# Part of the first-half products moved into the load phase, in an eight-core linear-attention kernel

## The chip, the cores and the metric

The kernel runs on the 8 cores of one Trainium2 chip, one image on each core. The time of a run is the device time of the slowest core, in microseconds (us). The profile is of one execution; its rows are those of the slowest core, core 4 here.

## What the kernel must compute

Each of 8 images has 256 channels of 128 x 128 pixels. With `gn` a group norm over 32 groups of channels (statistics over all pixels) and `ln` a layer norm, cut to what matters:

```python
xs  = tokens(gn(x))                      # 16384 tokens of 256 channels
q   = (xs + pos) @ Wq.T + bq             # pos: fixed sine position table
k   = ln((xs + pos) @ Wk.T + bk) * gK + bK     # over each of 8 heads of 32
v   = ln(xs @ Wv.T + bv) * gV + bV
S   = einsum('hnd,hne->hde', k, v) / 16384     # one 32x32 matrix per head
out = ln(2 * einsum('hnd,hde->hne', q, S)) * g_ln + b_ln
return x + image(out)
```

No token can be projected before the group norm of its channels is known, and nothing of `out` before `S`, a sum over all tokens, is complete.

## The kernel before

**Layout.** The channels are two halves of 128 (`c` = 0, 1), the partitions. The image is 32 groups of 512 pixels (`GROUPS`); a group is four tiles of 128 pixels and two pairs, so there are 64 pairs (`PAIRS`). The whole image stays in SBUF (`xr`), and a group's data are later replaced in place by a float16 high part (`hi`) and a low part (`lo`) of the normalised values. A projection of one tile and one half (`project`, L1147) is three float16 matmuls of 496 columns: high by `wkv_hi`, high by `wkv_lo`, low by `wkv_hi`. The 496 columns are k and v in a rotated basis with 31 numbers per head.

**Load phase.** SyncE loads setup data (`setup`, weights, `cst`), then the first half's groups and the second half's, in the sizes of `_loads` (L69), eight loads outstanding. VectorE takes each group's statistics (`half_stats`, L449). To shorten the end, it aggregates the first `FIRST_PART[c]` groups early (`aggregate_part`, L466) and puts the result in place of one entry (`place_part`, L473); `group_mean` (L457) aggregates that and the rest. TensorE averages over a group's channels (`group_norm_sums`, L1138), VectorE and ScalarE make the scale and shift. Setup work runs meanwhile: POOL makes `lmat` and `lvt` (L983), TensorE turns the weights, and the wait for `lmat_ready` stands ahead of its next products.

Once the first half's statistics are known, its first `EARLY` groups are treated while the second half still loads: ScalarE normalises four tiles (L800) and casts them (`high_first`, L811), POOL makes the low part (`early_low`, L1018); the groups in `POOL_EARLY` are normalised by POOL. TensorE then multiplies the first half of pairs 0 to 2, as many as there are PSUM places (`KVPS` = 3). Ahead of the second half's statistics it runs triples of matmuls without use (`keep_clock`, L1133), one for each group in `WARM`.

**Middle stage, 64 pairs.** Every engine runs a fixed order, in order:

- TensorE (`project_pair`, L1157): pair p waits for the first half's low part (`wait_first_half`), for `lo1_ready` of its group, and for the evacuation of pair p - 3; then two tiles of six matmuls. From pair 8 on, at every fourth pair and between its two tiles, it computes the scores of four older pairs, p - 8 to p - 5 (`scores`, L1174), which wait for their scaled values.
- VectorE (`phase1_pair`, L590): evacuates pair p, adding a table (`evacuate`, L539), inverts the deviations of pair p - 2, sums the squares of pair p - 1.
- ScalarE (`phase1_group`, L867): per group, two squares, two deviations, normalising and casting the second half of group g + 2, and three tiles of the first half of later groups (`late_tiles`, L243; `LATE` = 3), with a cast when a group is complete.
- POOL (L1070): per group, scaling the values of two pairs (`scale_v`, L1030), the low part of the second half of group g + 2 (`low_second`, L1022) and a late first-half low part (`late_low`, L1026).
- SyncE (L389): a table of a row pair for each pair, in four places; the table of pair p is asked for after the evacuation of pair p - 4.

```python
for g in range(GROUPS):
    p = 2 * g
    if g > 0:
        scale_v(p - 2)
    if 1 <= g < GROUPS - 2:
        low_second(g + 2)
    if g > 0:
        scale_v(p - 1)
    if late_group(g) is not None:
        late_low(late_group(g))
```

**Then** the small matrices are mixed (`mix`, `mix_matrix`, L1287), and a second pass of 32 groups multiplies all tokens again, normalises, turns back, adds a reloaded image and stores.

## Time and profile before

| what | us |
|---|---|
| median of 3 runs | 377.29 |
| lowest run | 376.19 |
| highest run | 421.72 |
| the profiled execution's own time | 376.66 |
| its span, first to last instruction, core 4 | 374.5 |
| spans of the 8 cores | 372.0 to 374.5 |

Rows give a start and a duration in us from the start of the span. PE is TensorE, DVE VectorE, ACT ScalarE, SP SyncE. A matmul's own duration overlaps the next one's; its cost is the distance of two starts. "x3" is the number of instructions merged in a row, and "[0.53 <-DMA ...]" is how long the engine had stood idle and what ended that.

### The profile page before, as it was taken

Reading aid. Unit: us, or ns where it says so; the run is one execution under the profiler, and the core shown is the slowest. Engines: PE = TensorE matmul, PEld = TensorE weight load, DVE = VectorE, ACT = ScalarE, POOL = GpSimd, SP = SyncE. Lnnn points to the kernel's source line nnn. Section 1 sums busy time; section 2 is a strip of 40 time slices with the busy share of each in tenths; the row PEclk is TensorE's granted clock in tenths of the full one; section 3 lists DMA queues with packets and bytes.
Section 4 is the critical chain, followed back from the end, with each engine's and each line's share of the span. In section 5 each row is a group of like instructions: output and inputs, shape, how many; then the busy total and the mean of one; then the engine's idle time right before and its main releaser. Section 6 shows DMA issues by size and latency. Waiting matters only on the chain.

```text
span 374.5 us, 10021 instructions; the slowest of 8 cores (372.0 to 374.5 us)
## 1 busy us (share of the span) xinstructions
PE 328.8 (88%) x3964; PEld 215.7 (58%) x3964; DVE 312.0 (83%) x705; ACT 292.3 (78%) x587; POOL 243.8 (65%) x269
## 2 busy tenths in 40 slices
PE   2502268999899999999999999989999999999994
PEld 2501123454455545555455555468999999999992
DVE  0789887999788988889988889867888888988985
ACT  1025796899799888989889767433899999999994
POOL 2524487389687887878778766520466766766794
PEclk9965586999999999999999999989999999999999
DMA  7999996376635243434442354586499999999446
GB/s 201 317 353 325 318 317 222 67 90 110 92 83 105 90 85 86 100 91 89 100 90 83 87 107 83 144 178 218 121 298 296 301 300 307 290 318 291 183 171 224
DMA packets 30926, 68.61 MB, mean 183 GB/s; under 512 B 2560, under 2 KB 11264, under 8 KB 29600
## 3 DMA queue, kind: packets, MB, share of 16 engines
q1 hardware_dynamic: 30832, 67.85, 65.5%
q8 instruction: 31, 0.51, 0.5%
q14 instruction: 15, 0.12, 0.1%
q0 software_dynamic: 48, 0.13, 0.1%
HBM read 51.06 MB, written 16.90 MB: 181 GB/s over the span
## 4 chain that ended last, share of the span: by engine, by line
PE 76%; DMA 15%; DVE 4%; ACT 1%; issue 1%; SPq 1%; POOL 0%; DVEq 0%; ACTq 0%; POOLq 0%
DMA x_image<-x_dram 15%; PE ps L1151 14%; PE ps L1152 13%; PE ps L1155 13%; PE ps L1234 7%; PE ps L1215 7%; PE ps L1217 7%; PE ps L1216 7%; PE ps L1183 5%; PE ps L1136 1%; DVE ssum L568 1%; PE ps L1289 1%; SPq L383 1%; DVE kv L547 1%; ACT sq L911 0%
## 5 line engine op out<-in xcount | busy, mean ns | idle before, releaser
L1151 PE MATMUL ps<-wkv_hi,x_image 128*128 128x496 f16 x256 | 96.4, 377 | 6.1 <-POOL x_image L1020 6.1
L1152 PE MATMUL ps<-wkv_lo,x_image 128*128 128x496 f16 x256 | 96.2, 376 | 0.0
L1155 PE MATMUL ps<-wkv_hi,x_image 128*128 128x496 f16 x256 | 96.1, 375 | 0.0
L547 DVE TENSOR_TENSOR kv<-ps,kvtab 128x992 f32<-128x992 f32 x63 | 74.8, 1188 | 19.2 <-PE ps L1155 18.8
L842 ACT ACTIVATE sq<-kv 128x992 f32<-128x992 f32 x63 | 64.9, 1030 | 21.5 <-DVE kv L547 20.0
L568 DVE TENSOR_REDUCE ssum<-sq 128x32 f32<-128x992 f32 x63 | 71.1, 1130 | 0.0
L1036 POOL TENSOR_TENSOR kv<-kv,factor 128x512 f32<-128x512 f32 x63 | 66.0, 1048 | 4.9
L1216 PE MATMUL ps<-sq,x_image 128*128 128x256 f16 x252 | 68.7, 273 | 0.0
L1217 PE MATMUL ps<-sq,x_image 128*128 128x256 f16 x252 | 68.7, 273 | 0.0
L1215 PE MATMUL ps<-sq,x_image 128*128 128x256 f16 x252 | 68.7, 273 | 0.0
L1042 POOL TENSOR_TENSOR x_image<-x_image,kv 128x1024 f32<-128x1024 f32 x22 | 51.9, 2358 | 21.9 <-ACT kv L935 19.1
L911 ACT ACTIVATE sq<-sq,orstd 128x256 f32<-128x256 f32 x124 | 52.9, 497 | 7.6 <-DVE orstd L656 7.6
L455 DVE BATCH_NORM_STATS2 stats<-x_image 128x6 f32<-128x512 f32 x64 | 39.8, 678 | 16.5 <-DMA x_image<-x_dram 16.4
L800 ACT ACTIVATE u<-x_image,rowshift,grstd 128x128 f32<-128x128 f32 x116 | 48.0, 479 | 0.7 <-DVE rowshift L501 0.7
L1024 POOL TENSOR_TENSOR x_image<-u,x_image 128x512 f16<-128x512 f32 x30 | 34.9, 1165 | 18.0 <-ACT x_image L835 18.0
L1151 PEld LDWEIGHTS ps<-wkv_hi,x_image 128*128 128x128 f16 x256 | 25.2, 98 | 34.1 <-issue 7.1
L648 DVE BATCH_NORM_STATS2 obn<-sq 128x6 f32<-128x256 f32 x124 | 43.3, 413 | 0.0
L935 ACT ACTIVATE kv<-ps,cst 128x512 f32<-128x512 f32 x60 | 42.9, 762 | 0.0
L1155 PEld LDWEIGHTS ps<-wkv_hi,x_image 128*128 128x128 f16 x256 | 25.2, 99 | 29.3 <-issue 1.1
L643 DVE TENSOR_TENSOR sq<-ps,sq 128x512 f32<-128x512 f32 x62 | 40.0, 681 | 1.9 <-PE ps L1217 1.9
L1152 PEld LDWEIGHTS ps<-wkv_lo,x_image 128*128 128x128 f16 x256 | 25.2, 98 | 27.2 <-issue 0.8
L1234 PE MATMUL ps<-cst,sq 128*128 128x128 f32 x248 | 32.4, 273 | 0.7 <-ACT sq L911 0.7
(160 smaller groups left out, 472.2 us busy)
## 6 DMA issues: line engine op xcount, KB each, us to landing
x_image<-x_dram SPq DMA_DIRECT2D x35, 512.0 KB, 6.9
kvtab<-vrow_dram SPq DMA_DIRECT2D x64, 248.0 KB, 3.8
y_dram<-x_image SPq DMA_DIRECT2D x22, 512.0 KB, 5.4
x_image<-x_dram SPq DMA_DIRECT2D x10, 1024.0 KB, 19.0
kvtab<-x_dram SPq DMA_DIRECT2D x4, 512.0 KB, 4.6
y_dram<-kvtab SPq DMA_DIRECT2D x4, 512.0 KB, 5.0
kv<-x_dram SPq DMA_DIRECT2D x3, 512.0 KB, 10.2
y_dram<-kv SPq DMA_DIRECT2D x3, 512.0 KB, 5.4
```

The source lines that it names most:

```text
L547: dve.tensor_tensor(halves_of(kept_places(kv[q][:])), halves_of(heads(kv_ps[p % KVPS])), table(p), ALU.add).then_inc(kv_evac, 1)
L568: dve.tensor_reduce(ssum[:, p % KVR, :], squares(p)[:].rearrange("p (h d) -> p h d", d=DK)[:, :, 0:NR], AX.X, ALU.add).then_inc(summed, 1)
L842: act.activation(squares(p)[:].rearrange("p (h d) -> p h d", d=DK)[:, :, 0:NR], kv[p % KVR][:].rearrange("p t (h d) -> p (t h) d", d=DK)[: ...
L911: ins = act.activation(z[i][:, t, :], z[i][:, t, :], ACT.Copy, scale=orstd[:, i, t:t + 1])
L1036: pool.tensor_tensor(v, v, factor_of(p).unsqueeze(3).broadcast_to([P, 2, HEADS, DK]), ALU.mult).then_inc(scaled, 1)
L1151: pe.matmul(out, hi(c, g)[:, px], wkv_hi[:, c, :], start=c == 0, stop=False)
L1152: pe.matmul(out, hi(c, g)[:, px], wkv_lo[:, c, :], start=False, stop=False)
L1155: return pe.matmul(out, lo(c, g)[:, px], wkv_hi[:, c, :], start=False, stop=c == CH - 1)
L1215: pe.matmul(out, hi(c, g)[:, px], m_hi[:, c, :], start=c == 0, stop=False)
L1216: pe.matmul(out, hi(c, g)[:, px], m_lo[:, c, :], start=False, stop=False)
L1217: mm = pe.matmul(out, lo(c, g)[:, px], m_hi[:, c, :], start=False, stop=c == CH - 1 and not in_psum(g, t))
L1234: mm = pe.transpose(t_ps[i][:, c, t * W:(t + 1) * W], z[i][:, t, c * P:(c + 1) * P], ident)
```

## The change

- The first-half products of pairs 3 to 5 (`FRONT`) move ahead of the second half's statistics. They go through two spare PSUM banks; ScalarE copies each tile to the pair's own place in SBUF (`kv`), between its early groups 6 to 8; POOL adds the table to them (`add_table`), ahead of its loop over groups; VectorE's evacuation of those pairs adds what lies there in place of the table.
- Ten early groups in place of 13, two of them normalised by POOL in place of three. In the first 16 groups of the middle stage ScalarE treats four late tiles per group, afterwards three.
- The second half is normalised, cast and split a group sooner: group g + 3 during group g, from group 0 on.
- Three warm-up triples in place of seven, and behind the copies. VectorE's early aggregation of the second half covers 16 groups in place of 24.
- Loads of the second half: five of four groups and five of two, in place of three and nine.
- Less setup data: `lone` is replaced by eight small copies of the bias on POOL, and `wqt` is made on the chip by two transposes and a ScalarE copy.
- In the mix, the two products of the first matrix come first.

```diff
 LQ = 8
-EARLY = 13
+EARLY = 10
 LATE = 3
-POOL_EARLY = (3, 7, 11)
-FIRST_PART = (28, 24)
-WARM = range(18, 32, 2)
+POOL_EARLY = (3, 7)
+FRONT = range(3, 6)
+FIRST_PART = (28, 16)
+WARM = range(26, 32, 2)
...
-    sizes = [[4] * 7 + [2, 1, 1], [4] * 3 + [2] * 9 + [1, 1]]
+    sizes = [[4] * 7 + [2, 1, 1], [4] * 5 + [2] * 5 + [1, 1]]
     return [(c, sum(sizes[c][:i]), size) for c in range(CH) for i, size in enumerate(sizes[c])]
...
-SETUP, NSETUP = _columns([("lrot", P), ("lone", P), ("wq", CH * C)])
-KEPT, NKEPT = _columns([("wqt", C), ("pos", P), ("cols", 9 * CH), ("unit", P + 1), ("blk8", P)])
+SETUP, NSETUP = _columns([("lrot", P), ("wq", CH * C)])
+KEPT, NKEPT = _columns([("pos", P), ("cols", 9 * CH), ("unit", P + 1), ("blk8", P)])
...
         lmat = sq[1][:, 0:256].rearrange("p (j d) -> p j d", j=CH)
-        lone_g = sq[1][:, 256:512].rearrange("p (j d) -> p j d", j=CH)
         bias_c = sq[1][:, 512:512 + KV]
         lvt = sq[0][:, 0:256].rearrange("p (j d) -> p j d", j=CH)
-        lone_gv = sq[0][:, 256:512].rearrange("p (j d) -> p j d", j=CH)
+        wqt = sq[0][:, 256:512]
         kvpos = u1[0][:, 0:KV]
...
         gn_ps = ps[:, 4, 0:2 * CH]
+        wqt_ps = ps[:, 3, 0:C]
         turned_ps = ps[:, 0:2, 0:KV]
...
+        front_ps = [ps[:, 5, 0:KV], ps[:, 4, 0:KV]]
...
-            tiles = [(EARLY + k // GTILES, k % GTILES) for k in range(LATE * g, LATE * (g + 1))]
+            first, end = (LATE * n + min(n, GROUPS // 2) for n in (g, g + 1))
+            tiles = [(EARLY + k // GTILES, k % GTILES) for k in range(first, end)]
             return [(n, t) for n, t in tiles if n < GROUPS]
...
             return setup[:, slice(*SETUP[name])]
-        unit, pos, wqt, lrot = (param(n) for n in ("unit", "pos", "wqt", "lrot"))
+        unit, pos, lrot = (param(n) for n in ("unit", "pos", "lrot"))
         ident = unit[:, 0:P]
...
                 dve.wait_ge(kv_proj, p + 1)
-                dve.wait_ge(tab_loaded[p % TABR], (p // TABR + 1) * 16)
+                if p in FRONT:
+                    dve.wait_ge(half_tabled, p - FRONT[0] + 1)
+                else:
+                    dve.wait_ge(tab_loaded[p % TABR], (p // TABR + 1) * 16)
                 if p >= KVR:
...
                     dve.wait_ge(scored, p - KVR + 1)
-                dve.tensor_tensor(halves_of(kept_places(kv[q][:])), halves_of(heads(kv_ps[p % KVPS])), table(p), ALU.add).then_inc(kv_evac, 1)
+                added = halves_of(kept_places(kv[q][:])) if p in FRONT else table(p)
+                dve.tensor_tensor(halves_of(kept_places(kv[q][:])), halves_of(heads(kv_ps[p % KVPS])), added, ALU.add).then_inc(kv_evac, 1)
...
+            act.wait_ge(wq_turned, 1)
+            act.copy(wqt, wqt_ps).then_inc(wqt_ready, 1)
             act.wait_ge(setup_pe, 1)
...
                 late = late_group(g)
-                more = 1 <= g < GROUPS - 2
+                more = g < GROUPS - 3
                 if g == GROUPS - 1:
...
                 if more:
-                    normalise_second(g + 2)
+                    normalise_second(g + 3)
                 if g > 0:
...
                 if more:
-                    high_second(g + 2)
+                    high_second(g + 3)
                 square(p + 1)
...
                 high_first(g)
+                for n in range(2 * (g - 6), 2 * (g - 5)) if 6 <= g < 9 else []:
+                    act.wait_ge(half_proj, n + 1)
+                    act.copy(kept_places(kv[FRONT[n // 2]][:, n % 2:n % 2 + 1, :]), heads(front_ps[n % 2].unsqueeze(1))
+                             ).then_inc(half_copied, 1)
             group_std(1)
...
-            for out, one, gain, bias in ((lmat, lone_g, 0, 1), (lvt, lone_gv, 5, 6)):
+            for out, gain in ((lmat, 0), (lvt, 5)):
                 for j in range(CH):
-                    pool.tensor_scalar(one[:, j, :], param("lone"), cols[:, bias, j:j + 1], None, ALU.mult)
                     ins = pool.tensor_scalar(out[:, j, :], lrot, cols[:, gain, j:j + 1], None, ALU.mult)
             link(ins)
-            pool.tensor_tensor(lmat, lmat, lone_g, ALU.add)
-            pool.tensor_tensor(lvt, lvt, lone_gv, ALU.add).then_inc(lmat_ready, 1)
+            for out, bias in ((lmat, 1), (lvt, 6)):
+                for h in range(P // DK):
+                    own = slice(h * DK, (h + 1) * DK)
+                    ins = pool.tensor_copy(out[own, :, (h + 1) * DK - 1], cols[own, bias, :])
+            ins.then_inc(lmat_ready, 1)
             pool.wait_ge(max_ready, 1)
...
                     early_normalise(g + 3)
+            def add_table(p):
+                pool.wait_ge(half_copied, 2 * (p - FRONT[0] + 1))
+                pool.wait_ge(tab_loaded[p % TABR], (p // TABR + 1) * 16)
+                halves = halves_of(kept_places(kv[p % KVR][:]))
+                pool.tensor_tensor(halves, halves, table(p), ALU.add).then_inc(half_tabled, 1)
...
             low_second(2)
+            for p in FRONT:
+                add_table(p)
             for g in range(GROUPS):
...
                     scale_v(p - 2)
-                if 1 <= g < GROUPS - 2:
-                    low_second(g + 2)
+                if g < GROUPS - 3:
+                    low_second(g + 3)
                 if g > 0:
...
             pe.wait_ge(kept_loaded, 16)
+            for j in range(CH):
+                mm = pe.transpose(wqt_ps[:, j * P:(j + 1) * P], wq_in[:, j, P:2 * P], ident)
+            mm.then_inc(wq_turned, 1)
             for i in range(2 * CH):
...
                 pe.matmul(bias_ps[:, at], bias.broadcast_to([P, P]), turn, start=True, stop=True)
+            pe.wait_ge(wqt_ready, 1)
             for j in range(CH):
...
-            def project(p, t, c, low_follows=False):
...
-                g, out = p // 2, kv_ps[p % KVPS][:, t, :]
+            def project(p, t, c, low_follows=False, into=None):
...
+                g, out = p // 2, kv_ps[p % KVPS][:, t, :] if into is None else into
                 px = slice((2 * (p % 2) + t) * W, (2 * (p % 2) + t + 1) * W)
-                pe.matmul(out, hi(c, g)[:, px], wkv_hi[:, c, :], start=c == 0, stop=False)
+                pe.matmul(out, hi(c, g)[:, px], wkv_hi[:, c, :], start=c == 0 or p in FRONT, stop=False)
                 pe.matmul(out, hi(c, g)[:, px], wkv_lo[:, c, :], start=False, stop=False)
...
                     pe.wait_ge(lo1_first, 1)
-                return pe.matmul(out, lo(c, g)[:, px], wkv_hi[:, c, :], start=False, stop=c == CH - 1)
+                return pe.matmul(out, lo(c, g)[:, px], wkv_hi[:, c, :], start=False, stop=c == CH - 1 or p in FRONT)
...
                 for t in range(2):
-                    for c in range(CH):
+                    for c in range(CH) if p not in FRONT else [1]:
                         mm = project(p, t, c)
...
+            for n in range(2 * len(FRONT)):
+                p, t = FRONT[n // 2], n % 2
+                if n % 4 == 0 or n == 2:
+                    wait_first_half(pe, p // 2)
+                if n >= 2:
+                    pe.wait_ge(half_copied, n - 1)
+                project(p, t, 0, into=front_ps[n % 2]).then_inc(half_proj, 1)
+            pe.wait_ge(half_copied, 2 * len(FRONT))
             for g in WARM:
...
             pe.wait_ge(mix_dve, 2)
-            for m in range(2):
-                mix_matrix(m, 0)
+            mix_matrix(0, 0)
             pe.wait_ge(copied_act, 2)
-            for m in range(2):
-                mix_matrix(m, 1).then_inc(mix_pe, 1)
+            mix_matrix(0, 1).then_inc(mix_pe, 1)
+            mix_matrix(1, 0)
+            mix_matrix(1, 1).then_inc(mix_pe, 1)
             mix_matrix(2, 0)
```

## Rows read from the trace of the kernel before

**Rows 1.** The page's chain that ended last: share of the span by engine.

```profile
PE 76%; DMA 15%; DVE 4%; ACT 1%; issue 1%; SPq 1%; POOL 0%; DVEq 0%; ACTq 0%; POOLq 0%
```

**Rows 2.** Busy time by stage; behind the engines PEclk, DMA share, GB/s.

```profile
5.00:59.40 54.40, 22.16 (x84) 12.96 (x84) 42.30 (x89) 28.76 (x65) 28.13 (x47) 0.72 1.00 320
65.50:243.10 177.60, 176.62 (x2548) 89.51 (x2549) 157.03 (x192) 152.76 (x283) 132.60 (x172) 1.00 0.47 94
```

**Rows 3.** The same view, while loads of four and of two groups ran.

```profile
20.00:38.00 18.00, 2.61 (x7) 1.70 (x7) 16.09 (x37) 8.07 (x14) 6.88 (x16) 0.55 1.00 337
44.00:56.00 12.00, 8.43 (x27) 2.83 (x27) 10.34 (x18) 12.00 (x30) 9.89 (x12) 0.78 0.99 320
```

**Rows 4.** Timeline of VectorE, the second half's two aggregations: start, duration, instruction.

```profile
55.53 0.80 DVE L471 BATCH_NORM_AGGREGATE mv_part<-stats 128x2 f32<-128x144 f32 x1
...
61.84 0.38 DVE L464 BATCH_NORM_AGGREGATE mv<-stats 128x2 f32<-128x51 f32 x1
```

**Rows 5.** Timeline of ScalarE in the load phase.

```profile
30.11 0.57 ACT L782 COPY u<-ps 128x496 f32<-128x496 f32 x1 [0.57 <-PE ps L1131]
...
39.60 3.19 ACT L800 ACTIVATE u<-x_image,rowshift,grstd 128x128 f32<-128x128 f32 x8 [0.75 <-DVE rowshift L501]
...
44.75 1.12 ACT L817 CAST x_image<-u 128x512 f16<-128x512 f32 x2
```

**Rows 6.** Timeline of TensorE in the load phase.

```profile
44.68 0.57 PE L1151 MATMUL ps<-wkv_hi,x_image 128*128 128x496 f16 x1 [6.12 <-POOL x_image L1020]
...
54.95 0.80 PE L1136 MATMUL ps<-wkv_hi 128*128 128x496 f16 x3 [1.40 <-DVE stats L455]
...
62.53 0.32 PE L1141 MATMUL ps<-mv,cst 128*128 128x1 f32 x2
```

**Rows 7.** Busy times of two single microseconds, columns as in rows 2.

```profile
49.00:50.00 1.00, 1.00 (x6) 0.48 (x5) 1.00 (x2) 1.00 (x4) 0.17 (x1) 1.00 1.00 360
...
56.00:57.00 1.00, 0.06 (x1) 0.07 (x2) 1.00 (x3) 1.00 (x4) 0.52 (x2) 0.50 1.05 397
```

**Rows 8.** Timeline of POOL at the start of the middle stage.

```profile
72.66 0.22 POOL L1033 TENSOR_TENSOR factor<-rstd 128x16 f32<-128x16 f32 x1 [2.72 <-DVE rstd L574]
...
78.85 0.22 POOL L1033 TENSOR_TENSOR factor<-rstd 128x16 f32<-128x16 f32 x1
...
80.15 1.16 POOL L1024 TENSOR_TENSOR x_image<-u,x_image 128x512 f16<-128x512 f32 x1
81.27 0.22 POOL L1033 TENSOR_TENSOR factor<-rstd 128x16 f32<-128x16 f32 x1
```

**Rows 9.** Table loads of pairs 4 and 5: issue, then time to landing.

```profile
L393 SPq DMA_DIRECT2D kvtab<-vrow_dram x1: 320/320/320, 68.7 to 68.7; - x1
...
DMA to landing us min/median/max: 5.3/5.3/5.3
...
L393 SPq DMA_DIRECT2D kvtab<-vrow_dram x1: 319/319/319, 69.8 to 69.8; - x1
...
DMA to landing us min/median/max: 5.4/5.4/5.4
```

**Rows 10.** POOL: two groups of the page, one instruction of its timeline.

```profile
L1036 POOL TENSOR_TENSOR kv<-kv,factor 128x512 f32<-128x512 f32 x63 | 66.0, 1048 | 4.9
...
L1042 POOL TENSOR_TENSOR x_image<-x_image,kv 128x1024 f32<-128x1024 f32 x22 | 51.9, 2358 | 21.9 <-ACT kv L935 19.1
...
30.76 0.71 POOL L1013 TENSOR_TENSOR kadd<-u,sq 128x248 f32<-128x248 f32 x1 [0.61 <-ACT u L782]
```

**Rows 11.** Timeline: the evacuation of pair 5, the first batch of scores.

```profile
78.52 1.18 DVE L547 TENSOR_TENSOR kv<-ps,kvtab 128x992 f32<-128x992 f32 x1
...
83.21 1.35 PE L1183 MATMUL ps<-kv 128*32 128x32 f32 x128
```

**Rows 12.** Timeline of ScalarE: the late tiles of two groups, one after the other.

```profile
75.68 1.25 ACT L800 ACTIVATE u<-x_image,rowshift,grstd 128x128 f32<-128x128 f32 x3
...
80.85 1.25 ACT L800 ACTIVATE u<-x_image,rowshift,grstd 128x128 f32<-128x128 f32 x3
```

9 lines of the change are left out of this document (5 added, 4 removed).

## The prediction

> **What bounds the kernel now.** I read the page's chain of waits first, then the busy times by stage, then engine by engine the 30 us where the change acts. The chain [rows 1] is 76% TensorE and 15% image loads. By stage [rows 2]: to 59.4 us the DMA engines are full (share 1.00, 320 GB/s) and the loads are the limit; from 65.5 to 243.1 TensorE is busy 176.6 of 177.6 us, so any time that TensorE stands still there is paid in full, and any product taken out of there is gained, if nothing else is late in its place. VectorE, ScalarE and GpSimd (POOL) are at 88, 86 and 75% in that stage, so "in its place" has to be read queue by queue. A matmul of 496 columns costs TensorE 0.21 us there: the stage holds 750 of them and 14 batches of scores at 1.35 us [rows 11], (176.6 - 18.9) / 750; four pairs take 48 x 0.21 + 1.35 = 11.4 us, a group of two pairs 5.71.
>
> **The load phase.** Setup data shrinks by 384 columns (128 of `lone`, 256 of `wqt`), x 4 B x 128 partitions = 196,608 B; at 320 GB/s that is 0.6 us less to load. Two loads of four groups replace four loads of two (8 groups, 2.10 MB): 337 GB/s while the fours ran against 320 while the twos ran [rows 3], 6.55 - 6.22 = 0.3 us. So the data end 0.9 us sooner.
> Against this, a rule speaks for more. Trainium skill, "SBUF — State Buffer", The DMA setup-cost knee: every transfer pays a roughly fixed 2 us, so coalesce. By that alone two loads fewer would be worth up to an estimated 4 us; here the 16 engines are busy at a share of 0.99 in the stretch of the twos [rows 3], with eight loads outstanding, so I take the 0.3.
> After the last group VectorE aggregates what the first part left out: 17 entries (99 numbers) instead of 9 (51). That took 0.38 us for 51 and 0.80 us for 144 [rows 4], so 0.60: +0.2. Net -0.7 us for the mean: it stood at 62.2 and would stand at 61.5.
>
> TensorE must then be free for it. ScalarE's early work sets that, as the warm-up matmuls now stand behind the six copies. It started at 39.6 [rows 5] and now starts 0.6 sooner, 39.0. Until the sixth copy: 32 tiles at 0.39 (eight in 3.19, the last overlapping by a tenth), 12.4; nine casts at 0.51 (two in 1.12, overlapping), 4.6; six copies of 496 columns at about 0.5 (the nearest, 128x496 out of PSUM, is 0.57 alone), 3.0. Sum 59.0. The nine warm-up matmuls for groups 26, 28 and 30 can start only there: at 0.41 us (1.2 GHz) they end at 62.7, at 0.21 (2.4 GHz) at 60.9. The first statistics matmul ran at 62.53 [rows 6]; it comes 0.2 later or 0.7 sooner. Which? Between 51.4 and 55.8 triples of warm-up matmuls with gaps up to 1.40 us ended with the granted clock falling, from 1.00 at 49 us to 0.50 at 56 us [rows 7], the last of those gaps in rows 6. The new order leaves six matmuls, a gap, six, a gap, and nothing for about 2 us ahead of 59.0. I take the half rate: **+0.2**, bounds -1.0 (full rate, and VectorE's 0.80 us aggregation no longer among the last groups) and +1.0 (two more warm-up triples at half rate, 2 x 0.4 extra).
> ScalarE itself gains (three groups fewer) but ends before the statistics in both. POOL's eight setup multiplications and two adds become four multiplications and eight small copies, ahead of matmuls that VectorE's bound maxima follow: the maxima are held by VectorE's own statistics order, so nothing. The two transposes and one ScalarE copy for `wqt` run beside the bias matmuls: nothing. Were that cover gone it is one 0.6 us copy, at 12 us, in a stage that the loads end.
>
> **The products of pairs 3 to 5.** 18 matmuls x 0.21 us = 3.8 us leave TensorE's busy stage. Would they be gained? TensorE can go no further than POOL lets it. In the kernel before POOL was idle for 2.72 us, from 69.9 (end of its low part of group 2) to 72.66 [rows 8]; now three table adds of 992 elements stand there, ahead of everything else in its queue. The third needs the table of pair 5, the second that of pair 4; SyncE loads those only after the evacuations of pairs 1 and 0, issued at 69.8 and 68.7, landing 5.4 and 5.3 us later [rows 9]: 75.2 and 74.0. The price of an add isn't in the trace. By 1048 ns for 512 elements it is 2.03 us, by 2358 ns for 1024 it is 2.28; an upper end is 2.84, from 0.71 us for 248 [rows 10]; a gain is excluded, as the adds only lengthen an in-order queue. I take 2.15, between the two large rows, to which 992 is nearest.
> Then, from starts in rows 8: a low part takes 1.12 (80.15 to 81.27), a value scaling with its factor 1.30 (78.85 to 80.15). Queue now: table 4 at 74.0, two adds 4.3, low part 3 (moved up a group): **79.4**. TensorE needs that low part for pair 6, which it used to start 54 matmuls after 65.5, at 76.8; without the wait it would be there after 36, at 73.0. It stands still for some 6 us, more than the 3.8 us it saved. Go on: late low part 10 (the fourth tile per group puts it here), scaling 0, low 4, scaling 1, late low 11, scaling 2, low 5, scaling 3. From 74.0 it is 4.3 + 5 x 1.12 + 4 x 1.30 = 15.1, so scaling 3 ends at **89.1**; before, at 81.27 + 0.29 + 1.05 = 82.6. TensorE's scores of pairs 0 to 3, in the middle of pair 8, wait for it: from 79.4 pairs 6, 7 and half of 8 take 6.3 us, scores of 0 and 1 are soon done, and scores 3 start at 89.1 and end at 89.4 instead of 84.5 [rows 11]. **+4.9 us**, bounds 4.6 (2.0 an add) and 6.3 (2.84). From there on everything is TensorE-bound as before, 11.42 us for four pairs, so it stays. At the next scores (in pair 12) TensorE wants pair 7 scaled 11.4 us after 89.1, at 100.5; POOL needs for four more scalings and four low parts 9.7 us, 98.8: no second wait.
>
> The clock: TensorE's 6 us without a matmul are more than the gaps after which it fell to 1.2 GHz at 56 us. From 44.68 [rows 6] to 48.8 it ran ten matmuls at half rate before it rose [rows 7]; ten here cost 10 x 0.21 = 2.1 us, and they fall into the 2.4 us that TensorE waits for scaling 3 anyway. Nothing, at that length.
>
> **ScalarE.** Four late tiles per group instead of three for 16 groups, and a cast every group. A group with three tiles and a cast took 5.17 us (75.68 to 80.85 [rows 12]); a fourth adds 0.385: 5.55, below TensorE's 5.71. Nothing on the path; without that cover, 16 times the excess. The normalisation and cast of group 3, put into the first group, delay ScalarE's squares and with them the evacuations by their length, an estimated 1.2 us (like three tiles); TensorE waits for POOL at that time, which covers it. Without POOL's wait it would be what TensorE meets next, 1.2 us of the 3.8 saved.
>
> **The mix.** The same six matmuls in another order, all ahead of the warm-up matmul and the second pass on TensorE's queue: nothing.
>
> **Sum.** +0.2 + 4.9 = +5.1 us. The profiled execution took 376.66 us (span 374.5 and 2.2 around it), so 381.8 by its clock; the median shown is 377.29, 0.6 above, so I predict **382.4 us**.
>
> **Rivals.**
> (a) POOL's adds don't gate, chance 0.10. For it: POOL had that idle gap of 2.72 us [rows 8] and is 75% busy in the stage. Against: the tables' landing. Even at no cost per add, table 5 at 75.2 and 10.8 us of queue give scaling 3 at 86.0. It needs scaling 3 by 82.0, so tables some 4 us sooner as well. Then evacuations are the limit: pair 8 starts after evacuation 5 (78.52 + 1.18 = 79.7 [rows 11]) instead of 78 matmuls after 65.5 (81.9), -2.2, and -0.7 from the loads: 374.4, not slower.
> (b) ScalarE takes over in the 16 groups of four tiles, 0.07. It decides from 5.71 us a group. At 5.9 it costs 16 x 0.19 = 3.0 more: 385.4. Against: 0.16 us spare by the rows.
> (c) The clock stays down, 0.09. If pairs 6, 7 and half of 8 (30 matmuls) all ran at half rate, 6.2 us, of which 2.4 are covered: +3.8, 386.2. For: the trace's fall after short gaps. Against: its rise after ten matmuls. By the Trainium skill, "TensorE: Matmul & The Clock Gate", HAM oscillation, matmul groups parted by waits can pay this cold start after every wait; rows 7 show it once.
> (d) Fewer loads give more than their rate, 0.03. By the rows that needs DMA engines idle between loads, and their share of 0.99 over 12 us leaves 0.1 us: 382.3. By the figure of the Trainium skill's page it would be 378.4.
> My forecast holds 0.71, with its own range 380.5 to 385.
>
> **Range and chances.** 378.0 to 386.0 leaves out (a), the dearer part of (c) and the ends of the rest, 0.18 or so. A 2% step (7.5 us) is about what a measurement of this kernel can tell from none. Slower by over 2% (384.8): most of (b) and (c) and the forecast's upper end, 0.16. Faster by over 2% (369.7): 0.02, the far end of (a). Within: 0.82.
>
> **What would show it.** Right: TensorE idle 5 to 7 us before the first matmul of pair 6, released by POOL's low part; a shorter wait within the first scores, released by POOL's scaling; POOL busy without a gap from about 74 to 89; adds near 2.15 us; the spacing of later scores still 11.42. Wrong: pair 6 starting by 77, adds that end before 76, ScalarE without idle time from 100 to 140, or the first second-half matmul more than 1 us off 65.6.

## The result, and the profile after

The changed kernel takes 381.72 us in the median of four runs (381.31 to 382.56), the kernel before 376.95 us beside it: a ratio of 1.0118 with an interval of [1.0085, 1.0152], 4.8 us more by the medians, 4.5 by the ratio. The medians, here and below, are of all executions, the ratios of the fast ones alone: in some executions the cores of a die show a lower granted clock and the time is some per cent longer, as in the 421.72 us of the kernel before. The prediction said 382.4 us. The profiled execution took 382.56 us; its slowest core, core 3, has a span of 380.7 us against 374.5 us before. The spans of all cores say that this is not one number:

```profile
core 1: 374.7 us, clock 0.950
...
core 3: 380.7 us, clock 0.944
...
core 6: 374.6 us, clock 0.938
core 7: 379.8 us, clock 0.936
```

Cores 0, 3, 5 and 7 end at about 380, the other four at 374.6 to 376.5. In the other three executions one, three and two cores end above 378 us, not always these. The time is that of the slowest, so two things have to be found: what all eight have more than before, and what four of them have on top.

**All eight.** The timeline of POOL on core 3, from the first table add to the scaling of pair 3:

```profile
69.39 2.12 POOL L1091 TENSOR_TENSOR kv<-kv,kvtab 128x992 f32<-128x992 f32 x1
73.92 4.17 POOL L1091 TENSOR_TENSOR kv<-kv,kvtab 128x992 f32<-128x992 f32 x2 [2.41 <-DMA kvtab<-vrow_dram]
78.05 1.16 POOL L1045 TENSOR_TENSOR x_image<-u,x_image 128x512 f16<-128x512 f32 x1
79.16 1.16 POOL L1049 TENSOR_TENSOR x_image<-u,x_image 128x512 f16<-128x512 f32 x1
...
87.84 1.05 POOL L1057 TENSOR_TENSOR kv<-kv,factor 128x512 f32<-128x512 f32 x1
```

L1091 is the table add, L1045 low part 3, L1049 the late low part, L1057 a scaling, here that of pair 3. POOL waits 2.41 us for the table of pair 4, makes two adds, and only at 79.2 is low part 3 done. The same stretch on TensorE (timeline of core 3, then, behind the dots, the last scores, and at the end one row of core 0):

```profile
79.31 0.57 PE L1184 MATMUL ps<-wkv_hi,x_image 128*128 128x496 f16 x1 [6.30 <-POOL x_image L1045]
...
251.93 0.63 PE L1216 MATMUL ps<-kv 128*32 128x32 f32 x48 [0.84 <-POOL kv L1057]
252.73 0.26 PE L1216 MATMUL ps<-kv 128*32 128x32 f32 x4 [0.17 <-DVE kv L601]
255.61 0.36 PE L1216 MATMUL ps<-kv 128*32 128x32 f32 x12 [2.63 <-issue]
...
89.06 0.46 PE L1216 MATMUL ps<-kv 128*32 128x32 f32 x32 [0.93 <-POOL kv L1057]
```

The first row is pair 6: 6.30 us of standing still, released by POOL's low part (3.84 to 6.55 us on the eight cores). The last row is core 0 within its first scores: 0.93 us for POOL's scaling, seen on cores 0, 1, 2, 5 and 7 (0.28 to 0.93). On cores 3, 4 and 6 there is no such wait, and the windows of core 3 say why (TensorE's busy time, matmuls, granted clock, DMA share, GB/s):

```profile
74.00:76.00 2.00, 0.00 (x0) 0.71 0.39 106
76.00:78.00 2.00, 0.00 (x0) 0.50 0.09 27
78.00:80.00 2.00, 0.69 (x2) 0.50 0.61 107
80.00:82.00 2.00, 2.00 (x6) 0.50 0.83 85
84.00:86.00 2.00, 2.00 (x9) 0.73 0.75 85
86.00:88.00 2.00, 2.00 (x11) 1.00 0.38 116
```

Behind the idle time the granted clock is 0.50 (1.2 GHz) through pair 6 and the first matmuls of pair 7; a window of 2 us holds six matmuls instead of eleven. TensorE then reaches the first scores at 88.51, when scaling 3, which ends at 88.89, is no longer awaited.

**Four of them.** Third and fourth row of TensorE's timeline: 12 matmuls ahead of the end of the last scores core 3 stands still for 2.63 us for nothing that the profile names ("issue"). Cores 0, 7 and 5 have the same wait at the same place, 1.72, 1.65 and 0.35 us; cores 1, 2, 4 and 6 have none. In the kernel before, waits of this kind lay elsewhere: 23 matmuls ahead of the end of the second scores (0.41 to 0.98 us on six cores), on one core, 21 ahead of the end of the last ones (0.39 us), and on one at two places in between (0.44 and 0.33 us).

Since later runs come from several chips, whose load phases differ by a microsecond, I measure by stage on each core: from the start of the first second-half product (the 65.5 of [rows 2]) to the end of the first 128 scores, and from the start of the last projection to the end of the last scores. Both are worked out from TensorE's timelines of all eight cores, in us, mean (least to most):

| kernel | start | to the end of the first scores | last scores |
|---|---|---|---|
| before | 65.65 | 19.09 (19.01 to 19.14) | 6.21 (6.17 to 6.41) |
| after | 65.85 | 23.02 (21.84 to 24.80) | 7.14 (6.17 to 9.09) |
| e1 no adds | 66.69 | 20.41 (20.18 to 21.51) | 7.46 (6.17 to 11.65) |
| e2 low part 3 first | 66.82 | 22.08 (21.73 to 22.67) | 6.21 (6.17 to 6.37) |
| e3 pair 3 alone | 66.61 | 19.63 (19.45 to 19.74) | 6.78 (6.17 to 8.07) |
| e4 no pair | 65.81 | 19.72 (19.71 to 19.76) | 6.98 (6.17 to 8.97) |
| e5 after, 100 more | 67.19 | 23.75 (22.54 to 25.37) | 9.51 (8.99 to 10.30) |
| e6 no adds, ScalarE relieved | 66.41 | 17.67 (17.66 to 17.69) | 6.49 (6.17 to 7.13) |
| e7 no pair, relieved, 100 more | 66.08 | 19.02 (19.01 to 19.02) | 8.75 (7.11 to 11.37) |
| e8 pair 3, relieved, 100 more | 66.14 | 17.76 (17.75 to 17.76) | 9.01 (8.24 to 9.70) |
| e9 after, 9 more | 66.64 | 23.24 (22.27 to 24.22) | 6.31 (6.18 to 6.39) |
| e10 pair 3, relieved, 50 more | 66.06 | 17.76 (17.75 to 17.76) | 6.55 (6.17 to 7.29) |
| e11 load phase alone | 66.86 | 19.03 (19.01 to 19.14) | 6.58 (6.17 to 8.13) |
| e12 three pairs, relieved, 50 more | 66.17 | 23.28 (22.07 to 24.63) | 6.32 (5.80 to 7.00) |

The stage in between takes 157.0 us on every core of the changed kernel and 157.0 to 157.7 before, without the waits of no named cause. So the change costs the mean core +0.2 ahead of the products, +3.9 up to the first scores, -0.9 in the stage in between (0.6 of it unnamed waits that are gone), +0.9 at the last scores and +0.4 behind them; the mean span grew by 4.65 us, from 373.1 to 377.8. Core 3 pays 5.7 and 2.9 in the two columns.

The +0.4 lie in the mix, from the end of the last scores to the first projection of the second pass. Cores 1, 4 and 6 take 2.9 us for it; cores 0, 2, 3, 5 and 7 take 4.0 to 4.4, and there the granted clock is 0.50 for 3.2 to 3.4 us (the same eight matmuls take 1.93 us on core 3 and 1.16 on core 1). In the kernel before this falls to two cores only (4.3 and 4.4 us; 3.0 on the other six).

### The profile page after: what moved, and what is told of

It is laid out like the page before. It is cut to its first block, busy times and chain, and to the rows that moved or that the text cites. A ratio compares the mean times of both kernels' runs of the same rounds, so it can differ in the third digit from the quotient of the medians.

```text
span 380.7 us, 10016 instructions; the slowest of 8 cores (374.6 to 380.7 us)
## 1 busy us (share of the span) xinstructions
PE 325.3 (85%) x3954; PEld 214.0 (56%) x3954; DVE 312.2 (82%) x705; ACT 296.9 (78%) x598; POOL 245.6 (65%) x270
## 4 chain that ended last, share of the span: by engine, by line
PE 71%; DMA 16%; DVE 6%; issue 2%; ACT 2%; POOL 1%; SPq 1%; DVEq 0%; ACTq 0%; POOLq 0%
DMA x_image<-x_dram 14%; PE ps L1184 13%; PE ps L1185 12%; PE ps L1188 12%; PE ps L1267 7%; PE ps L1250 7%; PE ps L1248 7%; PE ps L1249 7%; PE ps L1216 5%; DMA kvtab<-vrow_dram 1%; DVE ssum L581 1%; DVE kv L560 1%; POOL kv L1091 1%; PE ps L1330 1%; DVE stats L464 1%
## 5 line engine op out<-in xcount | busy, mean ns | idle before, releaser
L560 DVE TENSOR_TENSOR kv<-ps,kvtab 128x992 f32<-128x992 f32 x60 | 71.2, 1189 | 20.1 <-PE ps L1188 19.7
L857 ACT ACTIVATE sq<-kv 128x992 f32<-128x992 f32 x63 | 64.9, 1031 | 19.0 <-DVE kv L560 17.5
L1057 POOL TENSOR_TENSOR kv<-kv,factor 128x512 f32<-128x512 f32 x63 | 66.0, 1048 | 4.9
L815 ACT ACTIVATE u<-x_image,rowshift,grstd 128x128 f32<-128x128 f32 x120 | 49.1, 479 | 0.7 <-DVE rowshift L510 0.7
L1045 POOL TENSOR_TENSOR x_image<-u,x_image 128x512 f16<-128x512 f32 x30 | 34.9, 1164 | 9.6 <-ACT x_image L850 9.2
## 6 DMA issues: line engine op xcount, KB each, us to landing
kvtab<-vrow_dram SPq DMA_DIRECT2D x64, 248.0 KB, 3.5
```

Source lines behind the costliest of these rows:

```text
L560: dve.tensor_tensor(halves_of(kept_places(kv[q][:])), halves_of(heads(kv_ps[p % KVPS])), added, ALU.add).then_inc(kv_evac, 1)
L857: act.activation(squares(p)[:].rearrange("p (h d) -> p h d", d=DK)[:, :, 0:NR], kv[p % KVR][:].rearrange("p t (h d) -> p (t h) d", d=DK)[: ...
L1057: pool.tensor_tensor(v, v, factor_of(p).unsqueeze(3).broadcast_to([P, 2, HEADS, DK]), ALU.mult).then_inc(scaled, 1)
```

## The experiments

**First round: whose wait is it?** Theory POOL is the prediction's: the table adds. Its rival CLOCK says that the half rate after TensorE's idle time is what costs, theory STALL that the wait in the last scores does.

e1 leaves the three adds out:

```diff
-                    dve.wait_ge(half_tabled, p - FRONT[0] + 1)
-                else:
-                    dve.wait_ge(tab_loaded[p % TABR], (p // TABR + 1) * 16)
+                    dve.wait_ge(half_copied, 2 * (p - FRONT[0] + 1))
+                dve.wait_ge(tab_loaded[p % TABR], (p // TABR + 1) * 16)
...
-            for p in FRONT:
-                add_table(p)
```

> GpSimd's three table additions are left out (so the table is missing from pairs 3 to 5); VectorE waits for the copies and for the tables itself. All else is as in the changed kernel. Theory POOL (three additions of about 2.1 us and the 2.4 us wait for table 4 stand ahead of low part 3 and of the scalings): TensorE's wait of 4 to 6.5 us ahead of pair 6 goes to under 1 us, the scaling of pair 3 ends near 82 instead of 88.9, the first scores end by 85.5, and the kernel comes to 376.5 to 378 us. Theory CLOCK (TensorE's half-rate stretch after its waits in the load phase is what costs, whoever caused it): the first scores still end after 87 and the time stays above 380. Theory STALL (the issue stall in the last scores is the cost): the first scores end by 85.5 but the time stays at 380 or more wherever a stall of 1.5 us or more lies in the last scores.

Measured: 384.01 us, 1.0104 of the kernel before [1.0032, 1.0176], so the time that theory POOL gave was missed, and so was its first half: the first scores end at 86.1 to 87.9, after a start that is 0.8 us later than in the changed kernel's trace, and on five cores past the 87 of theory CLOCK. The stage falls from 23.02 to 20.41 us and the wait of pair 6 for POOL is gone, but scaling 3 ends at 85.05 on core 3 and not near 82, and the stage stays 1.3 us above the kernel before. VectorE's timeline on core 3 shows who is late next (first evacuations, the inverse of pair 0, the evacuation of pair 3):

```profile
67.74 2.28 DVE L559 TENSOR_TENSOR kv<-ps,kvtab 128x992 f32<-128x992 f32 x2
...
74.09 0.35 DVE L586 RECIPROCAL rstd<-kv 128x32 f32<-128x32 f32 x1 [1.77 <-ACT kv L878]
...
75.40 1.18 DVE L559 TENSOR_TENSOR kv<-ps,kv 128x992 f32<-128x992 f32 x1
```

VectorE waits 1.77 us for ScalarE's deviation of pair 0; in the kernel before that wait is 0.20 us. Everything behind it in VectorE's queue is later, and TensorE now waits there:

```profile
76.72 0.37 PE L1181 MATMUL ps<-wkv_hi,x_image 128*128 128x496 f16 x1 [2.92 <-DVE kv L559]
```

On top of it the unnamed waits of TensorE were there again, 0.45 to 4.92 us in the last scores of four cores and 0.75 to 3.5 us in the second scores of four. CLOCK has a part in the stage: behind the 2.9 us of waiting TensorE runs eight or nine matmuls at half rate on seven cores and 15 on core 1, 0.2 us more for each, and no later wait hides them.

e2 makes only the low part earlier:

```diff
-            for p in FRONT:
-                add_table(p)
+            add_table(FRONT[0])
+            low_second(3)
+            for p in FRONT[1:]:
+                add_table(p)
...
-                if g < GROUPS - 3:
+                if 1 <= g < GROUPS - 3:
                     low_second(g + 3)
```

> GpSimd makes the addition of pair 3, then low part 3, then the additions of pairs 4 and 5: low part 3 leaves the queue behind table 4, the sum of GpSimd's work is unchanged. Theory POOL: low part 3 ends near 73, pair 6 starts near 75 with a wait under 1.5 us, but the scaling of pair 3 still ends at 88.5 to 89 and the first scores end at 89 to 89.5, so that the time stays at 380.5 to 382. Theory CLOCK: with the wait ahead of pair 6 gone TensorE's clock stays at 1.00 through pairs 6 and 7, the first scores come by 86 and the time falls to 377 to 378.5.

Measured: 383.96 us, 1.0074 [1.0025, 1.0122], and on core 3 these two waits of TensorE in the stage:

```profile
77.44 0.37 PE L1186 MATMUL ps<-wkv_hi,x_image 128*128 128x496 f16 x1 [2.93 <-DVE kv L560]
88.36 0.46 PE L1218 MATMUL ps<-kv 128*32 128x32 f32 x32 [1.81 <-POOL kv L1057]
```

The wait ahead of pair 6 changes its releaser (VectorE) and halves, and the wait within the scores for POOL's scaling grows, on all eight cores (1.46 to 1.97 us). The stage loses 0.9 us of its 3.9. So POOL's adds set the first scores through the scalings, and low part 3 alone is worth little. CLOCK's 377 to 378.5 didn't come, but neither did its condition: behind the wait of 2.93 us seven to nine matmuls still run at half rate on every core. As the wait for the scaling comes after them on all eight, they cost nothing here.

e3 moves the products of pair 3 alone, e4 none:

```diff
-FRONT = range(3, 6)
+FRONT = range(3, 4)
...
-                for n in range(2 * (g - 6), 2 * (g - 5)) if 6 <= g < 9 else []:
+                for n in range(2 * (g - 6), 2 * (g - 5)) if 6 <= g < 6 + len(FRONT) else []:
```

> Only pair 3 has its first-half products in the load phase; pairs 4 and 5 go back to where they were. Its table is there early and its one addition of 2.1 us falls into the 2.7 us that GpSimd waits between low part 2 and table 4. Theory POOL: low part 3 ends by 74, no wait of TensorE ahead of pair 6 above 1 us, first scores end at 85 to 86 and the kernel comes to 376 to 378, as before. If three copies of ScalarE and the load phase are what costs, 378 to 380.

> No pair has its products moved, and no copies and additions are made; ten early groups, the second half normalised a group sooner, loads in fours and the smaller setup data stay. Theory POOL: 376.5 to 378, within 0.5 us of the kernel with pair 3 alone. If the ten early groups (six late tiles more in the scoring phase) or the earlier normalisation cost by themselves, it stays above 379.5.

Measured: 1.0068 [1.0038, 1.0098] for e3 and 1.0014 [0.9974, 1.0054] for e4, intervals that overlap. The adds of pairs 4 and 5 are worth 3.4 us in the stage (23.02 to 19.63), as theory POOL says. But e3's time, 381.99 us beside 378.85, isn't the 376 to 378 expected, and two things stay unexplained by POOL: pair 3's six products are worth 0.09 us only (19.72 to 19.63) instead of six times 0.21, and the last scores hold waits of up to 2.45 us on some cores of both kernels, 11 matmuls ahead of the end. The next round tests these two.

**Second round: TensorE's unnamed wait, and ScalarE's group 0.** In the page's list of DMA queues stands one of kind "instruction" (packets, MB, share of 16 engines), and in windows of half a microsecond on core 3, from 253.0, and core 1, from 248.0, one packet each:

```profile
q8 instruction: 31, 0.51, 0.6%
...
q8 instruction: 1, 0.02, 12.3%
...
q8 instruction: 1, 0.02, 13.1%
```

31 packets carry 0.51 MB, 16 kB a packet, for 3954 matmuls and as many weight loads: 255 instructions or some 128 matmuls a packet. On core 3 the packet comes in at 253.0 to 253.5 and the wait ends at 255.61; on core 1, where the last scores have no wait, at 248.0 to 248.5, about 2 us before the same place is reached (250.3). The Trainium skill, "Runtime: NRT & Kernel Launch", section Instruction fetch mechanics, says that an engine's instructions are streamed in blocks of 16 KiB (256 instructions) and that crossing into the next block is mostly hidden; the packets agree with the size, the waits differ on the hiding. That gives theory FETCH: the wait sits at a fixed matmul of the stream, and matmuls added ahead move it.

e5 adds 100 tiny matmuls in the setup:

```diff
             pe.matmul(spread_ps, ones6[0:6, :], top_diag[0:6, :], start=True, stop=True).then_inc(max_spread, 1)
+            for _ in range(100):
+                pe.matmul(ps[0:32, 2, 0:8], zero16[:, 0:32], zero16[:, 0:8], start=True, stop=True)
```

> The changed kernel with 100 tiny matmuls (zeros, 32 columns by 8) more on TensorE during the setup, near 19 us, where it has nothing to do until 27.8 us; nothing reads their result. They move every later matmul of TensorE 100 places back in its instruction stream. Theory FETCH (the 1.65 to 2.63 us in which TensorE waits for nothing the profile names, 12 matmuls ahead of the end of the last scores on cores 0, 3 and 7, is the arrival of the next block of TensorE's instructions, at a fixed place of the stream): no such wait lies 12 matmuls ahead of the end any more, the place is 112 matmuls ahead of the end, where the block has been asked for long before; the cores that end over 3 us above the quarter of the fastest cores become rarer (28 of 100 in the changed kernel), and the kernel comes to 379 to 380.5 us. Theory POOL alone: no change of the time beyond 0.5 us, as the wait ahead of pair 6 and the late first scores (87.4 to 90.9) stay.

Measured: 386.42 us, 1.0181 [1.0136, 1.0227], the highest ratio of all. The place was right and my expectation of what it does there wrong. TensorE's timeline on core 1:

```profile
248.78 1.56 PE L1218 MATMUL ps<-kv 128*32 128x32 f32 x151
253.61 0.37 PE L1218 MATMUL ps<-kv 128*32 128x32 f32 x9 [3.27 <-issue]
```

Nine scores and 103 more (64 scores, 32 scores, seven warm-up matmuls): the wait lies 112 matmuls ahead of the end, 100 from where it was, and now on all eight cores, 2.66 to 3.36 us. Scores are short: 160 of them take 1.64 us, some 10 ns each, against 0.21 us for a projection. A block of 128 is eaten in 1.3 us where it lies in the scores. If a block is asked for when the one ahead of it begins, which no run here shows by itself, it was asked for near 249.0 and usable at 253.6; where the place lies 12 ahead of the end, as in the changed kernel, TensorE on core 1 takes some 4.5 us from the one place to the other, little enough that any delay is seen.

What delays the packet stays open. In the changed kernel's trace the four cores with a wait are the four that come last to their last projection (246.4 to 248.0 us against 244.4 to 245.6 on the others), and they move less: in the 4 us from the first reload into `kv` on, 161 to 172 GB/s against 246 to 277. Neither holds elsewhere. In e1 the longest wait, 4.92 us, is on core 5, which starts its last projection second of the eight (244.0) and moves 251 GB/s; in e2, with the place at the same 12, cores that start theirs at 244.8 to 246.9 have no such wait.

e6 tests ScalarE, with the adds left out:

```diff
-            first, end = (LATE * n + min(n, GROUPS // 2) for n in (g, g + 1))
+            first, end = (4 * max(n, 0) for n in (g - 1, g))
...
-                if more:
+                if more and g > 0:
                     high_second(g + 3)
                 square(p + 1)
+                if g == 0:
+                    kv_std(p)
+                    high_second(g + 3)
+                    return
```

> GpSimd's three table additions are left out again (the table is missing from pairs 3 to 5), and ScalarE's group 0 is relieved: it normalises no late tile there, takes the deviation of pair 0 right behind the squares of pair 1 and makes the high part of group 3 behind that; late tiles come four by four from group 1 on. Theory SCALAR (without the additions the next to come last is ScalarE: four late tiles and the second half of group 3 stand ahead of its deviation of pair 0, so VectorE waits 1.78 us for it and evacuates pair 3 1.5 us later): that wait of VectorE goes to under 0.5 us, pair 3 is evacuated 1.2 to 1.9 us earlier counted from the first evacuation (7.66 us behind it in the run without the additions, 6.09 in the kernel before), and TensorE's wait ahead of pair 6, 2.9 us, falls below 1.7 us. If the tables or the evacuations themselves set it, TensorE's wait stays at 2.5 us or more.

Measured on core 3, VectorE and, below it, TensorE:

```profile
69.11 2.28 DVE L559 TENSOR_TENSOR kv<-ps,kvtab 128x992 f32<-128x992 f32 x2
...
73.59 0.34 DVE L586 RECIPROCAL rstd<-kv 128x32 f32<-128x32 f32 x1
...
74.90 1.18 DVE L559 TENSOR_TENSOR kv<-ps,kv 128x992 f32<-128x992 f32 x1
```

```profile
76.22 0.37 PE L1185 MATMUL ps<-wkv_hi,x_image 128*128 128x496 f16 x1 [1.06 <-DVE kv L559]
```

The wait for ScalarE is gone, pair 3 is evacuated 5.79 us behind the first evacuation (7.66 in e1), TensorE waits 1.06 us, and its clock stays at 1.00 throughout. The stage takes 17.67 us: 2.74 less than in e1 and 1.4 less than in the kernel before. Theory SCALAR holds, and this is the room that the moved products have when POOL's adds cost nothing. Not all of the 2.74 us is waiting: the eight half-rate matmuls of e1, some 1.6 us, are gone with it. In total e6's one execution took 380.67 us beside 379.22 for the kernel before, with unnamed waits of up to 4.03 us, so only its stage is read.

e7 and e8 put the relieved group 0 into kernels without additions left out, both with the 100 tiny matmuls:

> No products moved, ScalarE's group 0 relieved as in the run before, and the 100 tiny matmuls in the setup. Theories SCALAR and FETCH: the wait of 0.43 us within the first scores goes, no wait without a named cause in the last scores, and the kernel comes to 376.5 to 378, 0.5 to 2 us under the kernel before on this chip (378.85 in the last comparison). If neither counts, it is where the kernel without moved products was (378 to 381).

> As the run before, with the products of pair 3 alone moved into the load phase (one addition of 2.1 us on GpSimd, which falls between low part 2 and low part 3). If TensorE's products set the first scores once ScalarE is relieved, they end up to 1 us earlier than without moved products and the kernel comes to 376 to 377.5. If VectorE's evacuations and GpSimd's scalings set them, the time is the same as in the run before within 0.5 us.

Measured: 1.0016 [0.9988, 1.0045] and 1.0027 [0.9997, 1.0058], both without the gain expected. The stage does what SCALAR says, 19.72 to 19.02 and 19.63 to 17.76; between the two lie 1.26 us, which are six products of 0.21. But all eight cores of both wait 2.01 to 4.44 us eight matmuls ahead of the end of the 160 scores, one place from where e5 had it, and give it all back.

**Third round: the place chosen.** e9 is the changed kernel with nine tiny matmuls, e10 is e8 with 50 instead of 100:

> The changed kernel with nine tiny matmuls more on TensorE in the setup, so that the place in its stream at which it waited for nothing that the profile names lies 21 matmuls ahead of the end of the last scores, where it lay in the kernel before (0.39 us there, on one core of eight), instead of 12. Theory PLACE (nine places decide): waits there fall to under 0.5 us on all cores, the time falls by 1 to 2.5 us to 1.005 to 1.009 of the kernel before, and what is left, some 3 us, is the late first scores. Theory LATE (the place matters little; the cores that come late to the last scores, because their first scores were late, ask for the block while the reloads of x are already under way): waits of over 1 us stay on some late cores and the ratio stays at 1.011 to 1.016.

> As the kernel with the products of pair 3 alone and ScalarE's group 0 relieved, but with 50 tiny matmuls in the setup instead of 100: the place of the wait lies 61 matmuls ahead of the end of the last scores, where TensorE waits for a scaling of GpSimd anyway, and the place ahead of it 189, in the middle of the 160 scores and asked for during the projections. Theory FETCH: no wait of 2 to 3.5 us, 8 or 9 ahead of the end of the 160 scores, as all eight cores had it with 100; the last scores end at 246 to 249; the kernel comes to 376 to 378, 0.993 to 0.998 of the kernel before. If the wait is not tied to the place, it stays on most cores and the time at 379.5.

e9 gave 1.0089 [1.0056, 1.0122]. TensorE's timeline on core 1, where the place is now 21 ahead of the end:

```profile
253.19 0.58 PE L1218 MATMUL ps<-kv 128*32 128x32 f32 x43 [0.84 <-POOL kv L1057]
254.08 0.39 PE L1218 MATMUL ps<-kv 128*32 128x32 f32 x21 [0.31 <-issue]
```

No core waits more than 0.37 us there, the latest ones included, so LATE falls for this execution: the last scores take 6.31 us instead of 7.14. That the nine places did it is not shown, as e2 has no wait with the place at 12 either. In the total the gain can't be told from none, as its interval overlaps that of the changed kernel; the first scores are as late as ever (23.24).

e10 gave 376.46 us beside 379.60, 0.9922 [0.9894, 0.9951]: faster than both kernels, by less than one per cent against the kernel before. POOL and TensorE on core 4:

```profile
71.38 2.11 POOL L1095 TENSOR_TENSOR kv<-kv,kvtab 128x992 f32<-128x992 f32 x1
73.60 1.16 POOL L1049 TENSOR_TENSOR x_image<-u,x_image 128x512 f16<-128x512 f32 x1
```

```profile
83.45 1.35 PE L1222 MATMUL ps<-kv 128*32 128x32 f32 x128
...
246.87 0.25 PE L1222 MATMUL ps<-kv 128*32 128x32 f32 x3 [0.84 <-POOL kv L1061]
247.78 0.73 PE L1222 MATMUL ps<-kv 128*32 128x32 f32 x61 [0.66 <-issue]
```

One add, ready before low part 3 is due; 128 scores in one piece; and the block's place 61 ahead of the end, where 0.3 to 0.9 us are left of the wait on six cores. The stage gives 1.3 us of the 3 gained against the kernel before; where the rest comes from isn't settled. Against e8 the fifty tiny matmuls are better than a hundred; whether they are better than none is not shown, as no run has this kernel without them.

e11 has the load phase's data alone (loads in fours, smaller setup data, the cut at group 16; the new order in the mix stays too):

```diff
-FRONT = range(3, 6)
+FRONT = range(0)
-EARLY = 10
+EARLY = 13
-POOL_EARLY = (3, 7)
+POOL_EARLY = (3, 7, 11)
-WARM = range(26, 32, 2)
+WARM = range(18, 32, 2)
...
-                    normalise_second(g + 3)
+                    normalise_second(g + 2)
```

> The load phase's data alone: the loads in fours, the smaller setup data with wqt transposed on the chip, and the part of the statistics cut at group 16; early groups (13), late tiles, the second half's order, the warm-up matmuls and the products are as in the kernel before. By the steps of the prediction (0.9 us less data, 0.2 us for the bigger last aggregation) the first second-half product starts 0.7 us earlier than in the kernel before, at a mean of 64.9 to 65.1 us against 65.65, and the kernel comes to 0.997 to 1.000 of it. If the transfers are set by something else than their bytes, it starts where it did (65.5 to 65.8); if by the number of the loads, earlier than 64.6.

Measured: 1.0005 [0.9980, 1.0031]; the first second-half product starts at 65.57 to 68.46, mean 66.86. That is outside all three expectations, and it can't be held against the 65.65 of the kernel before, whose trace was not taken in this comparison (376.66 us there, a median of 379.60 here). By the time the load phase's edits are worth less than half a per cent either way; whether they give 0.7 us stays open.

e12 is e10 with all three pairs, the control that separates the adds from everything else:

```diff
-FRONT = range(3, 4)
+FRONT = range(3, 6)
```

> The run with pair 3 alone, ScalarE's group 0 relieved and 50 tiny matmuls in the setup, but with the products of pairs 3 to 5 in the load phase again, so with all three table additions on GpSimd: the two differ in FRONT alone. Theory POOL (the two further additions, 4.2 us, and the wait for table 4 ahead of low part 3 set pair 6 and the scaling of pair 3): TensorE waits 4 us or more ahead of pair 6, the scaling of pair 3 ends 4 to 5.5 us later than with pair 3 alone, the first scores end at 87.5 to 91 (82.7 to 84.8 with pair 3 alone), and the kernel comes to 3 to 5 us more than with pair 3 alone, 1.001 to 1.006 of the kernel before. If relieving ScalarE and moving the place of TensorE's wait was all that the change lacked, it comes to 0.990 to 0.996.

This run was on a chip on which the kernel before takes 402.58 us, and its granted clock is 0.81 in long stretches of the middle stage, so only the ratio and the stage compare: 1.0084 [1.0043, 1.0126] against e10's 0.9922 [0.9894, 0.9951], and 23.28 us against 17.76. POOL and TensorE on core 0:

```profile
74.70 4.16 POOL L1095 TENSOR_TENSOR kv<-kv,kvtab 128x992 f32<-128x992 f32 x2 [2.38 <-DMA kvtab<-vrow_dram]
78.82 1.16 POOL L1049 TENSOR_TENSOR x_image<-u,x_image 128x512 f16<-128x512 f32 x1
```

```profile
80.08 0.57 PE L1190 MATMUL ps<-wkv_hi,x_image 128*128 128x496 f16 x1 [6.12 <-POOL x_image L1049]
```

Theory POOL holds with ScalarE relieved and the block elsewhere: the two further adds and the wait for table 4 cost 5.5 us. The ratio came out 0.2% above the range expected.

## Why the prediction came out, point by point

**POOL's queue (+4.9).** The mechanism is the one predicted, by e12 against e10 and by e3. Adds 2.12 and 2.09 us (2.15 said), table 4 at 73.92 (74.0), low part 3 done at 79.2 (79.4), scaling 3 at 88.89 (89.1), pair 6 after 6.30 us of standing still (some 6; 3.84 to 6.55 on the eight cores), later scores 11.42 us apart as before. But these agreements are core 3's. Table 4 comes at 72 to 75.5 elsewhere, on cores 1 and 6 without any wait for it, and over all cores the stage grew by 3.9 us and not 4.9. The landing of a table should have been a range, not the one date of [rows 9].

**The clock ("nothing").** This step missed a little in its size. Ten half-rate matmuls, 2.1 us, inside a spare wait of 2.4 us were assumed. The eight cores ran 7 to 14 of them: on core 0 the half rate lasted from 79.4 to about 82 us, on core 3 until after 84 us. On cores 3, 4 and 6, with 13 or 14, the spare wait was used up, and TensorE and not scaling 3 sets the first scores. It is the beginning of rival (c), and no more: on the other five cores the first scores end 0.5 us behind scaling 3, on these three 0.65 to 0.97 us, so the half rate costs up to 0.5 us instead of 3.8. That core 3 needs 24.80 us for the stage and core 0 only 22.60 is in the main POOL's date: counted from the first product, scaling 3 ends after 23.8 us on core 3 and after 22.1 on core 0. As [rows 7] showed once, and as the Trainium skill, "TensorE: Matmul & The Clock Gate", section HAM oscillation, puts it, matmul groups parted by waits pay a cold start; this trace agrees on all eight cores, behind each wait ahead of pair 6 (3.84 to 6.55 us). Where the wait is 1.06 us, in e6, the clock doesn't fall.

**ScalarE's group 0 ("an estimated 1.2 us, covered").** Covered it was, but the price was too low: 2.74 us of the stage once POOL is out of the way (e1 against e6, half-rate matmuls included), more than half of what the moved products could give. The group 3 normalisation was counted; that four late tiles and a cast also stand ahead of the deviation of pair 0, for which VectorE waits with pair 3 behind it, was not.

**Rival (a)** priced the kernel without POOL's gate at 374.4 us. e1 shows the step that would have missed: the evacuations don't come at the old dates. e6 shows that the room is there, 1.4 us of the 2.2 that the rival counted.

**ScalarE in the 16 groups.** Busy 39.54 us of 40 from 100 to 140 us on core 3, TensorE 40.00 of 40: not on the path, as said, and rival (b) fell. The margin was thin: the 0.46 us of idle time are less than the 1.1 that 0.16 us in each 5.71 would leave, and close to the "without idle time" that was named as a sign of being wrong.

**The load phase (+0.2).** The mean start moved by 0.2 us, by way of both bounds: the nine warm-up matmuls run at full rate on cores 2 and 3 (2.06 us, first product at 64.9 to 65.1) and at half rate on most others (3.5 to 3.9 us, 65.4 to 66.9). On cores 0 and 7 the start is more than 1 us off 65.6, which was named as a sign of being wrong. The single terms are not shown, as e11 separates nothing.

**What wasn't in the sum at all:** the block of TensorE's instructions. It costs the mean core 0.9 us in the last scores and core 3 2.9, while unnamed waits of 0.6 us in the stage before it are gone. In the profiled execution core 5 has nearly none of it (0.35 us) and a span of 379.9 us, so the time would have been about 1 us less without it: the total landed near 382 partly by a term that the prediction didn't hold, in place of the part of the +4.9 that didn't come on every core. That is luck. Core 3 of the changed kernel against core 4 of the kernel before, the slowest of each: 0.5 us earlier at the first second-half product, 5.8 more up to the first scores, 1.2 less up to the last ones, 2.7 more in these and 0.7 less behind them. Only the second is what the prediction added up; the others happen to come to 0.3 us.

**The mix ("nothing").** Where the clock stays up the mix takes 2.9 us, and 3.0 before, so its order cost nothing. But the half rate behind the last scores, on five cores instead of two, was not in the sum: +0.4 us for the mean core. Four of the five are those with an unnamed wait in the last scores, core 2 has none there, and no run tries what brings it on.

## What to carry to other kernels

Taking work off the engine that bounds a stage gains only up to the next queue's date, so write down for each in-order queue when its next product is due before work is put into it: here three adds of 2.1 us in POOL's 2.7 us gap and four tiles ahead of one square root ate 3.8 us of products, while one pair, with ScalarE relieved, gave its six times 0.21 us in full. When an engine waits for no named cause, count its instructions: a wait that keeps its place in the stream on all cores is a block of instructions, and a few idle matmuls in the setup move it to where the engine waits anyway, or, wrongly chosen, onto the path of every core (shown here for fifty against a hundred). Compare kernels by stages between marks on the same core when spans differ between cores and chips.

## What the runs showed of the hardware that was not expected

TensorE stops for its own instructions. In the kernel before, core 2's unnamed waits stand at the 472nd, 1363rd and 2254th of its recorded matmuls, 891 apart, which is seven blocks of some 127; in the changed kernel the four cores wait at the 2890th, and in every kernel here with an unnamed wait in the last 112 matmuls of the scores it stands at the 2890th or 2891st, whatever work lies there. From the first second-half product to the last score the fourteen traces hold 105 unnamed waits of over 0.25 us, and each of them ends 1.1 to 1.7 us behind the end of a packet of the queue of kind "instruction". In runs with 9, 50 and 100 matmuls added ahead the wait in the last scores moved by exactly that many. It costs 0.3 us where it falls 21 ahead of the end of the last scores, 0.3 to 0.9 us 61 ahead, and 2 to 4.4 us on every core where a block begins at the end of 160 short scores; from the start of the packet to the next matmul it is 2.3 us on core 3 of the changed kernel.

The granted clock fell to 0.50 within TensorE's wait for pair 6 on core 3, between 74 and 76 us, and rose again between 84 and 86 us, after some 14 matmuls at half rate.
